# The attention stage of a graph network on one core: softmax over 14 units at once on 112 partitions

## What was changed

Projection and scores of a unit stay as they were, but the scores of 14 units are put into one PSUM tile of 112 partitions (14 units by 8 heads): for each unit the constant matrices for the score and bias matmuls are read through a shifted window that is zero outside the unit's 8 columns. Maxima and sums are scanned once in each unit on its own, the 14 end values are carried from unit to unit by a small matmul to 8 partitions, a scan of 14 columns and a small matmul back, and then the scans run again with the carried start. The weights of a unit are spread from 8 rows to 128 partitions by one matmul with a constant pick matrix. The value projection, the weighing, the output matmuls and the norm of a unit run 19 or more units behind its projection. Destination features are spread in place in the resident `slots`, so their copy from SBUF to SBUF falls away; the destination list is loaded for the bounds. The inverse root of the norm moves from GpSimd (`pow`) to ScalarE (Ln, then Exp), and `rows` and `sv` have one buffer. The constants (1.2 MB) are made in `prepare`, stored to DRAM and loaded when attention starts. All stages are unrolled.

```diff
+BG = 14
+BATCHES = UNITS // BG
...
+LAG = BG + 5
...
+            sp.wait_ge(att_made, 3)
+            sp.wait_ge(picks, 3)
+            sp.wait_ge(groups, 3)
+            sp.wait_ge(heads, 3)
+            sp.wait_ge(heads_turned, 1)
+            sp.dma_start(m.att_consts, att[:, :]).then_inc(att_out, 16)
...
+            pick = att[0:BP, C_SEL:C_SEL + BG * P].rearrange("p (k f) -> p k f", k=BG)
+            nc.gpsimd.memset(pick, 1.0).then_inc(picks, 1)
+            pool.wait_ge(picks, 1)
+            nc.gpsimd.affine_select(out=pick, in_=pick, compare_op=ALU.is_ge, fill=0.0, base=0,
+                                    pattern=[[P, BG], [1, P]], channel_multiplier=-HD).then_inc(picks, 1)
+            pool.wait_ge(picks, 2)
+            nc.gpsimd.affine_select(out=pick, in_=pick, compare_op=ALU.is_ge, fill=0.0, base=HD - 1,
+                                    pattern=[[-P, BG], [-1, P]], channel_multiplier=HD).then_inc(picks, 1)
...
+        bound = ring("bound", [BP, ET + 1], I32, size=2)
...
+        al = ring("al", [BP, ET], size=2)
...
+        batch_scores = [bank(f"scores{q}", [P, 512]) for q in range(2)]
+        sv = bank("sv", [P, 512])
+        rows = bank("rows", [P, 512])
+        links = bank("links", [P, 4, 2 * BG])
...
+        def edges_of(n):
+            return m.slots[:, first_edge(n):first_edge(n) + ET]
+
...
+        def window(first, rows_, k):
+
+            return consts[0:rows_, first + (BG - 1 - k) * H:first + (BG - 1 - k) * H + BP]
+
+        def at_end(stage):
+
+            def run(n, q):
+                if n % BG == BG - 1:
+                    stage(n // BG)
+            return run
...
-            pipeline(sp, UNITS, [(load, -1)])
...
+            def load_bounds(n, q):
+
+                b, k = n // BG, group_of(n)
+                reuse(sp, eq_ready, b - 1)
+                first = first_edge(n)
+                sp.dma_start(bound[b % 2][k * H:(k + 1) * H, :],
+                             m.dst_list[1 + first:2 + first + ET, :].rearrange("e o -> o e")
+                             .to_broadcast([H, ET + 1])).then_inc(d_loaded[b % 2], 16)
+
+            sp.dma_start(consts[:, :], m.att_consts).then_inc(consts_in, 16)
+            straight(UNITS, [(load_edges, -1), (load_bounds, 0)])
...
-            def root(n, q):
...
-            straight(UNITS, [(scatter, 5), (gather, -2), (root, 3)])
+            straight(UNITS, [(scatter, LAG + 4), (gather, -2)])
...
-            def turn_sums(n, q):
...
-            def spread_weights(n, q):
...
+            def scores(n, q):
+
+                b, k = n // BG, group_of(n)
+                pe.wait_ge(consts_in, 16)
+                pe.wait_ge(eT_ready, n + 1)
+                if n % BG == 0:
+                    reuse(pe, sc_ready, b - 1)
+                nc.tensor.matmul(batch_scores[b % 2][0:BP, 0:ET], window(C_BIAS, ED, k), eT[q % 2][:, :],
+                                 start=(n % BG == 0), stop=False, skip_group_check=True)
+                pe.wait_ge(prod_ready, n + 1)
+                nc.tensor.matmul(batch_scores[b % 2][0:BP, 0:ET], window(C_HEADS, P, k), prod[q % 2][:, :],
+                                 start=False, stop=(n % BG == BG - 1), skip_group_check=True
+                                 ).then_inc(sc_done, 1)
+
+            def tops_up(b):
+                pe.wait_ge(top_ends, b + 1)
+                nc.tensor.matmul(links[0:H, 0, :], head_of, ends.rearrange("p a k -> p (a k)"),
+                                 start=True, stop=True).then_inc(top_up, 1)
+
+            def tops_down(b):
+                pe.wait_ge(top_ready, b + 1)
+                nc.tensor.matmul(links[0:BP, 1, 0:BG], of_head, top[b % 2][:, 1:BG + 1],
+                                 start=True, stop=True).then_inc(top_down, 1)
...
+            def weights_and_values(n, q):
+
+                b, k = n // BG, group_of(n)
+                reuse(pe, va_ready, n)
+                nc.tensor.matmul(sv[:, ET:2 * ET], m.Wv[:, :], edges_of(n), start=True, stop=True)
+                pe.wait_ge(al_ready, b + 1)
+                nc.tensor.matmul(sv[:, 0:ET], pick[:, k, :], al[b % 2][:, :], start=True, stop=True
+                                 ).then_inc(sv_done, 1)
 
             def out_rows(n, q):
+                reuse(pe, u_ready, n)
                 pe.wait_ge(va_ready, n + 1)
-                reuse(pe, u_ready, n - 1)
                 for j in range(ER):
                     cut = slice(j * P, (j + 1) * P)
-                    nc.tensor.matmul(rows[q % 2][:, j, :], xd[q][:, cut], m.ident[:, :], start=True, stop=False)
-                    last = nc.tensor.matmul(rows[q % 2][:, j, :], va[q % 2][:, cut], m.Wo[:, :],
+                    nc.tensor.matmul(rows[:, cut], edges_of(n)[:, cut], m.ident[:, :],
+                                     start=True, stop=False)
+                    last = nc.tensor.matmul(rows[:, cut], va[q % 2][:, cut], m.Wo[:, :],
                                             start=False, stop=True)
                 last.then_inc(o_done, 1)
 
-            pipeline(pe, UNITS, [(out_rows, 3), (scores, 1), (turn_sums, 2), (turn, 0), (project, 0), (spread_weights, 2)])
+            straight(UNITS, [(at_end(tops_down), 3), (at_end(sums_down), 5), (out_rows, LAG + 1), (scores, 1),
+                             (turn, 0), (weights_and_values, LAG), (project, 0), (at_end(tops_up), 2),
+                             (at_end(sums_up), 4)])
 
         @block.scalar
         def _(act):
+            nc.scalar.preload_act_table_set("natural_log_exp_and_others")
...
+            def take_queries(n, q):
...
+            def take_values(n, q):
+                act.wait_ge(sv_done, n + 1)
+                reuse(act, va_ready, n - 1)
+                nc.scalar.activation(v[q % 2][:, :], sv[:, ET:2 * ET], ACT.Identity, bias=m.bqkv[:, 2:3]
                                      ).then_inc(v_ready, 1)
...
-            def penalty(n, q):
...
+            def take_scores(b):
+                act.wait_ge(sc_done, BG * (b + 1))
+                reuse(act, arg_ready, b)
+                nc.scalar.activation(sc[:, :], batch_scores[b % 2][0:BP, 0:ET], ACT.Identity, bias=m.bb[:, 0:1]
                                      ).then_inc(sc_ready, 1)
...
+            def exps(b):
+                act.wait_ge(arg_ready, b + 1)
+                reuse(act, den_ready, b)
+                nc.scalar.activation(ex[:, :], arg[:, :], ACT.Exp).then_inc(ex_ready, 1)
+
+            def root(n, q):
+
+                act.wait_ge(mv_ready, ER * n + ER)
+                nc.scalar.activation(lnv[q][:, :], mv[q][:, :, 1], ACT.Ln, bias=m.eps[:, 0:1]).then_inc(ln_ready, 1)
+                act.wait_ge(ln_ready, n + 1)
+                reuse(act, shift_ready, n - RING + 1)
+                nc.scalar.activation(rstd[q][:, :], lnv[q][:, :], ACT.Exp, scale=-0.5).then_inc(rstd_ready, 1)
...
-            pipeline(act, UNITS, [(take_scores, 1), (take_turned, 0), (penalty, 0), (norm, 4), (take_projected, 0),
-                                  (exps, 1)])
+            straight(UNITS, [(norm, LAG + 3), (take_turned, 0), (root, LAG + 2), (take_values, LAG),
+                             (at_end(exps), 4), (take_queries, 0), (at_end(take_scores), 1)])
 
...
+            def spread_features(n, q):
+
+                reuse(dve, xd_ready, n)
+                first = first_edge(n)
+                nc.vector.tensor_tensor_scan(edges_of(n)[:, ::-1], m.same[:, first + 1:first + 1 + ET][:, ::-1],
+                                             edges_of(n)[:, ::-1],
+                                             m.slots[:, first + ET:first + ET + 1] if n else 0.0,
+                                             ALU.mult, ALU.add).then_inc(xd_ready, 1)
...
+            def bounds(b):
+
+                dve.wait_ge(d_loaded[b % 2], 16 * BG * (b // 2 + 1))
+                nc.vector.tensor_tensor(tmp[:, :], bound[b % 2][:, 0:ET], bound[b % 2][:, 1:ET + 1], ALU.is_equal
+                                        ).then_inc(eq_ready, 1)
+                dve.wait_ge(eq_ready, b + 1)
+                nc.vector.tensor_scalar(pen[:, :], tmp[:, :], 1.0, FAR, ALU.subtract, ALU.mult
+                                        ).then_inc(pen_ready, 1)
+                dve.wait_ge(pen_ready, b + 1)
+                nc.vector.tensor_reduce(out=thru[:, :], in_=pen[:, :], axis=mybir.AxisListType.X, op=ALU.min
+                                        ).then_inc(thru_ready, 1)
+
+            def local_tops(b):
+
+                dve.wait_ge(sc_ready, b + 1)
+                nc.vector.tensor_tensor_scan(mx[:, 0:ET][:, ::-1], pen[:, ::-1], sc[:, ::-1], -FAR,
+                                             ALU.add, ALU.max).then_inc(local_ready, 1)
+                dve.wait_ge(thru_ready, b + 1)
+                nc.vector.tensor_scalar(ends[:, 1, :], group, thru[:, 0:1], None, ALU.mult)
+                dve.wait_ge(local_ready, b + 1)
+                nc.vector.tensor_scalar(ends[:, 0, :], group, mx[:, 0:1], None, ALU.mult).then_inc(top_ends, 1)
+
```

(208 more changed lines are left out.)

134 lines of the change are left out of this document (29 added, 105 removed).

## What the kernel has to compute

```python
src, dest = (edge_index[0], edge_index[1])
Q = (V[src] @ Wq + bq).reshape(-1, H, HD)
K = (V[dest] @ Wk + bk).reshape(-1, H, HD)
Vv = (V[dest] @ Wv + bv).reshape(-1, H, HD)
bias = E @ Wb + bb
scores = jnp.einsum('ehd,ehd->eh', Q, K) / np.float32(np.sqrt(HD)) + bias
m = jax.ops.segment_max(scores, dest, num_segments=N)
ex = jnp.exp(scores - m[dest])
den = jax.ops.segment_sum(ex, dest, num_segments=N)
alpha = ex / den[dest]
Hagg = jax.ops.segment_sum(alpha[..., None] * Vv, dest, num_segments=N)
O = Hagg.reshape(N, H * HD) @ Wo + bo
...
x = _layernorm(x + attention(x), axis=-1)
```

## Where the time went without the edit

| | us |
|---|---|
| median of 3 runs | 2305.7 (2302.08 to 2308.51) |
| the profiled execution's own time | 2306.2 |
| its span in the profile | 2304.5 |
| busy in the span: TensorE, VectorE, ScalarE, GpSimd | 1939.2, 1733.1, 1282.8, 1675.5 |
| attention in the span, from its first transfer to the end | 1664 to 2304.5 |

### One profiled run, no edit

One profiled execution on the slowest core, in us unless ns is written; L12 is line 12 of the kernel. 1 busy time (PEld: TensorE's weight loads), 2 busy tenths in 40 slices (PEclk: granted clock), 3 DMA queues, 4 the chain that ended last, 5 costly groups with the idle time before them and its releaser, 6 DMA issues. The chain is left out here.

```text
span 2304.5 us, 50250 instructions
## 1 busy us (share of the span) xinstructions
PE 1939.2 (84%) x12179; PEld 1572.2 (68%) x12179; DVE 1733.1 (75%) x6173; ACT 1282.8 (56%) x2943; POOL 1675.5 (73%) x1677
## 2 busy tenths in 40 slices
PE   5887999999999999999466665777688888888885
PEld 4776888889999999999344444555455555555554
DVE  2665667677777777777577777999878888888885
ACT  2544555555555555565366665777655555555553
POOL 4666677777777777777477766777568888888885
PEclk9998999999999999999799996555599999999997
DMA  4879888788655665555477774555422222222220
GB/s 115 151 142 137 169 172 189 167 189 193 192 182 182 203 201 192 183 181 187 135 203 202 204 201 126 145 148 144 129 77 78 75 75 78 74 73 75 72 66 15
DMA packets 373968, 329.59 MB, mean 143 GB/s; under 512 B 95050, under 2 KB 286606, under 8 KB 373904
## 3 DMA queue, kind: packets, MB, share of 16 engines
q1 hardware_dynamic: 320052, 254.59, 41.5%
q0 software_dynamic: 50176, 73.50, 13.2%
q10 hardware_dynamic: 3696, 1.06, 0.2%
HBM read 136.63 MB, written 180.33 MB: 138 GB/s over the span
## 5 line engine op out<-in xcount | busy, mean ns | idle before, releaser
L982 POOL DMA_INDIRECT gs_l<-y_table,src_row x392 | 396.4, 1011 | 153.0 <-issue 95.0
L821 POOL DMA_INDIRECT gs<-in_x_dram,src_idx x196 | 199.7, 1019 | 131.1 <-issue 55.2
L1284 POOL DMA_INDIRECT out_dram<-fin_at,final_to x196 | 229.3, 1170 | 49.2 <-issue 49.2
L995 PE MATMUL pt_l<-ident,gs_l 128*128 128x128 f32 x392 | 109.2, 371 | 178.7 <-DMA gs_l<-y_table,src_row 176.8
L1268 POOL DMA_INDIRECT gs_at<-x_table,src_row x196 | 194.5, 993 | 75.2 <-issue 32.8
L832 POOL DMA_INDIRECT row_of_node<-slot_row,slot_to x196 | 193.5, 987 | 65.3 <-issue 65.0
L840 POOL DMA_INDIRECT src_row<-row_of_node,src_idx x196 | 196.7, 1003 | 59.7 <-issue 59.7
L825 POOL DMA_INDIRECT gd<-in_x_dram,dst_idx x196 | 188.9, 964 | 61.7 <-issue 61.7
L995 PEld LDWEIGHTS pt_l<-ident,gs_l 128*128 128x128 f32 x392 | 48.2, 172 | 254.1 <-issue 115.0
L787 DVE TENSOR_TENSOR u<-ob,cf 128x512 f32<-128x512 f32 x98 | 67.5, 689 | 192.6 <-PE ob L571 192.6
L550 PE MATMUL yb<-MG,r 128*128 128x128 f32 x1568 | 198.2, 282 | 0.0
(11 more groups left out here) (178 smaller groups left out, 5903.5 us busy)
## 6 DMA issues: line engine op xcount, KB each, us to landing
x_in<-in_x_dram SPq DMA_DIRECT2D x98, 256.0 KB
y_table<-y1s SPq DMA_DIRECT2D x98, 256.0 KB
y_table<-y2s SPq DMA_DIRECT2D x98, 256.0 KB
x_table<-x1s SPq DMA_DIRECT2D x98, 256.0 KB
out_dram<-fins SPq DMA_DIRECT2D x98, 256.0 KB
skip_in_l<-skip_rows SPq DMA_DIRECT2D x196, 128.0 KB
dst_wide<-dst_list SPq DMA_DIRECT2D x49, 256.5 KB
y_table<-rows_s SPq DMA_DIRECT2D x98, 128.0 KB
```

Source lines behind the costliest of these rows:

```text
L821: nc.gpsimd.indirect_dma_start(out=gs[h][:, j, :], out_offset=None, in_=a["x"], in_offset=bass.IndirectOffsetOnAxis(ap=m.src_idx[:, col:co ...
L982: nc.gpsimd.indirect_dma_start(out=gs[q][:, j, :], out_offset=None, in_=src_table, in_offset=bass.IndirectOffsetOnAxis(ap=m.src_row[:, col ...
L995: last = nc.tensor.transpose(pt[q % 2][:, j * P:(j + 1) * P], gs[q][:, j, :], m.ident[:, :])
L1284: nc.gpsimd.indirect_dma_start(out=out, in_=fin[q][:, j, :], in_offset=None, out_offset=bass.IndirectOffsetOnAxis(ap=m.final_to[:, col:col ...
```

## Forecast, written ahead of the run

It took TensorE's step, looping through the single `rows` buffer, as the bound: 61 + 79 x 5.6 + 50 + 65 = 618 us, plus some 15, 633 against 640 for attention. It predicted 2293 us, between 2250 and 2335.

## Measured

New time over old: 1.0571, so slower.

The changed kernel took 2440.25 us (2429.13 to 2444.27, 4 runs) against 2307.11 us (2302.08 to 2310.48) for the kernel before on the same chip: a ratio of 1.0571, 95% interval 1.0529 to 1.0614. It is 5.7% slower.

What follows compares the result with a forecast made beforehand.

Steps and rivals of the forecast that it cites:

- picture of a step: Attention after the change: 4.2 us of TensorE work plus 0.45, 0.48 and 0.39 us and small hops, about 5.6 us.
- The sum itself: Attention: 61 + 79 x 5.6 + 50 + 65 = 618 us, plus some 15 us: 633 against 640.
- The loop: One `rows` buffer: TensorE's next step waits for bias addition, after products, after query copy; step about 5.6 us.
- The batch work: Stalls where TensorE waits for carries or long scans delay the bias addition: 7 us for each of 7 batches, 50 us.
- The strongest counter-case: Carries, long reciprocal and late weights stall each batch by 13 us rather than 7: 2335 us; slower overall given 0.33.
- VectorE at 3.4 us a unit: Attention: VectorE's estimated time per unit once its small 8-partition operations run once for 14 units.
- VectorE 88% busy: Attention before the change: VectorE's small-operation chain and TensorE, 87% busy, set the pace together at 6.2 us a unit.
- GpSimd's floor of 5.1 us a unit: Attention without GpSimd's root: two gathers and two scatters, 1.93 + 2.35 us busy plus 0.8 us of issue.
- Fill and drain: Ends of attention from the lag of 19: fill of 19 steps at 3.2 us, drain of 23 at 2.8 us.
- Making and loading the constants: Making, storing and loading the constants, and starting: some 15 us on top of the 618 us sum.

## Looking back

### Why the prediction was wrong

The prediction was 2293 us, 0.6% faster, with 2250 to 2335 as its range; the kernel took 2440, 5.7% slower. Its picture of a step was right. What failed was the clock of TensorE, for which its sum had no term and which cost most, and next to it the two ends of attention, which it put too short. The clock alone does not decide the sign: held at full speed, it left the kernel 1.8% slower. The sum itself, 633 us against 640 for attention, would give 2299 us (2305.7 less 7); the prediction does not say where the further 6 us to 2293 come from.

The main cause: in the changed kernel TensorE's first stage of a step waits for the bias addition of the step before, which stands behind the products in VectorE's order. That wait is 1.42 us in every plain step (a step is one pass of TensorE through its list of stages, a plain one has no carry in or next to it), and the carries add four of 1.5 to 2.4 us to a batch of 14 units. Under these waits the chip granted TensorE 1.2 GHz instead of 2.4 for part of the time (mean 0.87 and 0.81 of full speed in two stretches of 200 us, 1.00 before). With idle matmuls in the same waits, and no wait removed, the clock was 0.99, the 78 steps from the first output step to the last projection took 501.9 us instead of 581.3, and the ratio to the kernel before fell from 1.057 to 1.018: some 90 of the 133 us that the change lost. With the bias addition moved ahead of the products, a change of order alone, it fell to 1.0084 (wait 0.58 us, plain step 5.13 us). With both edits it was 0.9926. Without the carries, but with the loop, it was 1.0244, and slow steps remained.

The waits before, with a clock of 1.00, two neighbouring steps of 6.19 us in TensorE's timeline:

```profile
2000.62 0.49 PE L1353 MATMUL rows_at<-ident,xd_at 128*128 128x128 f32 x2 [0.64 <-DVE va_at L1463]
...
2006.81 0.49 PE L1353 MATMUL rows_at<-ident,xd_at 128*128 128x128 f32 x2 [0.64 <-DVE va_at L1463]
```

Point by point:

- The loop. The prediction found it by reading the orders of the engines against the single `rows` bank: query copy, products, bias addition, output matmul. It is there, in the traces, link by link. The step was put at 5.6 us and is 5.97 at full clock; over 79 steps that is 29 us too few. The matmuls were undersized: from the first of a step to the end of the last it is 4.56 us (3.97 between the starts of the first and the last, 0.59 for the last), not 4.2. The wait behind them was sized well: 1.42 us, where 0.45, 0.48 and 0.39 us plus small hops were put for the three operations in it.
- The batch work. 7 us of stalls a batch were estimated; at full clock a batch takes 90.8 us, 7.3 more than 14 steps of 5.97. This term held. The strongest counter-case, 13 us of stalls and 2335 us, was not what came: in the changed kernel a batch takes 18 to 26 us more than 14 such steps (101.6 to 109.2 us), and with the clock held all but 7.3 of that goes.
- The clock. This is the step that failed, a term put at nothing without a reason. All terms took matmul durations from a trace in which TensorE's longest wait in a step of attention was 0.64 to 0.72 us, in steps of 6.1 to 6.3, and the clock was full through nearly all of that stage, and carried them to a schedule that makes it wait about twice as long in every step. It cost 79 us in the 78 steps alone.
- VectorE at 3.4 us a unit. With the clock held it is busy 210 us of 400 (1800 to 2200 us), in steps of 6.49 us on average (90.8 / 14): 3.4. The work left that engine as told; it was not what ended a step any more. "VectorE 88% busy" before was true, and worth little here: it is 45% after, and the kernel is slower.
- GpSimd's floor of 5.1 us a unit was never reached in the changed kernel; it waits for finished rows. The floor was a fair one: with the bias first a plain step takes 5.13 us and ends on TensorE's wait of 0.58 us for the bias, and GpSimd in that run hardly waits for data any more between its two gathers and two scatters (pauses of 0.30 us around operations of about 1 us, from 1870 to 1889 us).
- Fill and drain. 61 us were put for the fill and it took 80.6 (first matmul at 1681.0, first output step at 1761.6); 65 for the drain and it took 98.8 (2342.9 to the end). That is 53 us too few. A fill step without a carry was close (3.38 us for 3.2), a drain step less so (3.38 for 2.8); the carries that fall into both ends stood in the batch term instead (7 us each), and the half clock at the start was in no term. The drain is 8 output steps that still have carries among them (43.5 us), 11 of 3.38 (37.2) and 18.1 us behind the start of the last one. Both ends stayed as long in the run with idle work, 79.6 and 101 us, so they are most of what still lay between that run and the prediction.
- Making and loading the constants: 15 us were put for these and the start. Attention began 9.4 us later than before and its first matmul came 7.5 us into it instead of 4.9. In the four variants, with the same constants, it began at 1664.9 us (both edits), 1672.6 (idle work), 1675.1 (bias first) and 1682.3 (no carries), so what the constants cost ahead of attention stays open.

The sum closes: against 633 us predicted for attention with its start, 778 were measured. 89 are in the middle (581 for 492; the clock is 79 of it, and the rest is the longer step less the carries of two batches, which fall into the fill and the drain), 20 in the fill, 34 in the drain and 2 at the start, 145 in all.

The Trainium skill, page "TensorE: Matmul & The Clock Gate", section "A second HAM failure mode: psum-queue depth-cycling", says of another kernel that frequent short idles between groups of matmuls make the clock swing between its two levels. The trace agrees: 19 steps of 7.65 us stand among 31 of 5.97.

### What to carry to other kernels

A change that takes work off one engine can hand the end of the step to an in-order chain through a buffer with one copy; look for the stage that another engine waits for first and move it ahead of stages that wait late themselves. Here that was a change of order alone, and it took the ratio from 1.057 to 1.008. When TensorE will wait longer than it did, don't carry its matmul durations over: put a price at the lower clock beside the one at the full clock (7.65 us against 5.97 for a step here), and give the lower one a chance of its own. Idle matmuls in the waits are a quick way to see whether the clock is the cause: here the granted clock rose from 0.84 to 0.99 between 1800 and 2300 us and the time fell, though work was added. Price the ends of a longer lag step by step, with the carries and the last unit's way out in them: here they took 179 us where 126 were put.

### What the runs showed of the hardware that was not expected

With a wait of 1.42 us in a step of 5.97 the clock was not steadily low. It held for eight plain steps in a row in one batch (1864.8 to 1912.6 us) and from 1970 us on fell in about every other one, with the same waits. In the kernel before, with waits like 0.64 us in 6.19, it held through the stage, and with the bias first, at 0.58 us in 5.13, in the plain steps but for one or two after a carry.

A slow step did not bring on another slow plain step: no two of the 19 steps of 7.65 us stand next to each other, and the next one is mostly of 5.97 us again. What makes the clock rise there, and why it held for eight steps once, is not shown.
